# Time mixing and channel mixing in one pipeline: where the receptance, the first keys and the norm statistics stand in the order

### What is the reference?

```python
x = inputs
h = _ln(x, ln1_g, ln1_b)
h1 = _time_shift(h)
xk = h * tm_mix_k + h1 * (1.0 - tm_mix_k)
xv = h * tm_mix_v + h1 * (1.0 - tm_mix_v)
xr = h * tm_mix_r + h1 * (1.0 - tm_mix_r)
k = xk @ tm_Wk
v = xv @ tm_Wv
r = xr @ tm_Wr
wkv = _wkv(k, v, -jnp.exp(time_decay), time_first)
x = x + jax.nn.sigmoid(r) * wkv @ Wo
h = _ln(x, ln2_g, ln2_b)
h1 = _time_shift(h)
xk = h * cm_mix_k + h1 * (1.0 - cm_mix_k)
xr = h * cm_mix_r + h1 * (1.0 - cm_mix_r)
kc = jnp.square(jax.nn.relu(xk @ cm_Wk))
rc = jax.nn.sigmoid(xr @ cm_Wr)
return x + rc * (kc @ cm_Wv)
```

### Which lines change?

It reorders the same work on three engines.

- TensorE: all transposes of the second norm come first, then the receptance of both sequences, then the transposes of the third norm of both, then the first two key blocks of both. Before, receptance and second-norm transposes alternated by sequence, as did third-norm transposes and keys. The receptance now goes to bank 0, behind the transposes that `h2_cols` is read from, so it waits for `h2_ready`; the router's logits, in the same bank, wait for `r_done`, and the keys no longer do.
- ScalarE: both `h2_cols`, then the third norm of sequence 1, then `shares(0)`, the copies `xa_cols`, and both `r_tanh`. Before, `h2_cols` and `r_tanh` alternated, then `shares(0)`, then the third norm. In `shares` the four Relus come first, then a wait for all of them, then the three exponentials.
- VectorE: the spread of a statistic follows its `bn_stats` at once, behind a wait for VectorE's own work; before, one other step stood between them. `gate_values` is part of `second_sum`; the three norms share one `moments` tile for each sequence.

The diff, cut where only brackets and indents move:

```diff
-        moments = {k: bufs(f"moments_{k}", [P, NT, 6]) for k in (1, 2, 3)}
+        moments = bufs("moments", [P, NT, 6])
...
-                    for u in range(U):
-                        if "M" in parts:
-                            if "C" in parts and follows(c):
-                                pe.wait_ge(R["rc_done"][u], c)
-                            mixed_columns(bank(u, 3, 0, T), h1_cols[u], "tm_Wr", 0, D
-                                          ).then_inc(R["r_ready"][u], 1)
-                        if "C" in parts:
+                    if "C" in parts:
+                        for u in range(U):
                             pe.wait_ge(R["normed2_ready"][u], c * NT + NT)
                             turn(bank(u, 0), normed2[u], R["turned2"][u])
-                    for u in range(U):
-                        if "R" in parts:
+                    if "M" in parts:
+                        for u in range(U):
+                            if "C" in parts:
+                                pe.wait_ge(R["h2_ready"][u], c + 1)
+                            mixed_columns(bank(u, 0, 0, T), h1_cols[u], "tm_Wr", 0, D
+                                          ).then_inc(R["r_ready"][u], 1)
+                    if "R" in parts:
+                        for u in range(U):
                             pe.wait_ge(R["normed3_ready"][u], r * NT + NT)
                             turn(bank(u, 2), normed3[u], R["turned3"][u])
-                        if "C" in parts:
+                    if "C" in parts:
+                        for u in range(U):
                             pe.wait_ge(R["h2_ready"][u], c + 1)
-                            if "M" in parts:
-                                pe.wait_ge(R["r_done"][u], m + 1)
                             for k in (0, 1):
                                 channel_keys(u, k, bank(u, 3, k * T, (k + 1) * T))
                     if "R" in parts:
                         for u in range(U):
                             pe.wait_ge(R["xa_cols_ready"][u], r + 1)
+                            if "M" in parts:
+                                pe.wait_ge(R["r_done"][u], m + 1)
...
-                        below(TAKE_OUT, -1.0, 0.0)
-                        below(TAKE_STATE, -1.0, U_PLUS_W)
-                        below(KEEP_STATE, 1.0, MINUS_U_W)
-                        act.wait_ge(R["args_ready"][u], m * 4 + 2)
+                        act.wait_ge(R["args_ready"][u], m * 4 + 4)
                         act.activation(take[u][:, :, 1, :], below_peak[u][:, 0:2, :], ACT.Exp, scale=-1.0
                                        ).then_inc(R["exps_ready"][u], 1)
-                        below(KEEP_OUT, 1.0, 0.0)
-                        act.wait_ge(R["args_ready"][u], m * 4 + 3)
...
-                    for u in range(U):
-                        if "C" in parts:
+                    if "C" in parts:
+                        for u in range(U):
                             act.wait_ge(R["turned2"][u], c + 1)
                             act.activation(h2_cols[u][:, 1:T + 1], bank(u, 0, 0, T), ACT.Identity,
                                            bias=vec(V_B2), scale=vec(V_G2)).then_inc(R["h2_ready"][u], 1)
-                        if "M" in parts:
-                            act.wait_ge(R["r_ready"][u], m + 1)
-                            act.activation(r_tanh[u][:, :], bank(u, 3, 0, T), ACT.Tanh, scale=0.5
-                                           ).then_inc(R["r_done"][u], 1)
+                    if "R" in parts:
+                        normalise(3, r, 1, gated, normed3)
                     if "M" in parts:
                         shares(0)
                     if "R" in parts:
-                        normalise(3, r, 1, gated, normed3)
                         for u in range(U):
                             act.wait_ge(R["turned3"][u], r + 1)
...
+                    if "M" in parts:
+                        for u in range(U):
+                            act.wait_ge(R["r_ready"][u], m + 1)
+                            act.activation(r_tanh[u][:, :], bank(u, 0, 0, T), ACT.Tanh, scale=0.5
+                                           ).then_inc(R["r_done"][u], 1)
...
                     for j in range(NT):
-                        q.step(dve.bn_stats(moments[k][u][:, j, :], src[u][:, j, :]))
-                    return q.n
-
-                def spread(q, k, u, taken):
-                    settle(dve, q.sem, q.turn * q.per_turn + taken, vec_passed)
+                        q.step(dve.bn_stats(moments[u][:, j, :], src[u][:, j, :]))
+                    settle(dve, q.sem, q.turn * q.per_turn + q.n, vec_passed)
...
+                    dve.wait_ge(R["x1_ready"][u], m + 1)
...
                     if "M" in parts:
-                        dve.wait_ge(R["x1_ready"][0], m + 1)
-                        summed0 = stats(qm, 2, x1, 0)
-                        first_sum(qm, m, 1)
-                        if "R" in parts:
-                            places(r)
-                        spread(qm, 2, 0, summed0)
-                        dve.wait_ge(R["x1_ready"][1], m + 1)
-                        summed1 = stats(qm, 2, x1, 1)
-                    if "C" in parts:
-                        gate_values(qc, c, 1)
-                    if "M" in parts:
-                        spread(qm, 2, 1, summed1)
+                        for u in range(U):
+                            first_sum(qm, m, u)
+                            if u == 1 and "R" in parts:
+                                places(r)
+                            stats(qm, 2, x1, u)
                         qm.close()
                     if "C" in parts:
-                        gated1 = second_sum(qc, c, 1)
-                        spread(qc, 3, 1, gated1)
+                        second_sum(qc, c, 1)
                         qc.close()
```

23 lines of the change are left out of this document (7 added, 16 removed).

### What does the profiler show before the change?

One profiled execution on the slowest core, in us unless ns is written; L12 is line 12 of the kernel. 1 busy time (PEld: TensorE's weight loads), 2 busy tenths in 40 slices (PEclk: granted clock), 3 DMA queues, 4 the chain that ended last, 5 costly groups with the idle time before them and its releaser, 6 DMA issues.

```text
span 713.0 us, 14924 instructions
## 1 busy us (share of the span) xinstructions
PE 633.4 (89%) x4107; PEld 522.3 (73%) x4108; DVE 470.3 (66%) x1518; ACT 366.8 (51%) x818; POOL 272.0 (38%) x574
## 2 busy tenths in 40 slices
PE   4498898889875399999988999999999999999995
PEld 3387797779764299999934678777777777877773
DVE  4888888889733355545425677778777777777742
ACT  3477768777734244454401455455554555545542
POOL 2315556756365421112044333344433443332201
PEclk9699999999987599999999999999999999999998
DMA  5081111111101577777400000000000000000000
GB/s 144 15 245 54 42 48 59 59 52 37 60 31 44 184 238 253 225 244 227 125 23 12 4 5 17 16 15 15 15 15 15 15 7 8 15 16 8 8 9 15
DMA packets 39458, 46.99 MB, mean 66 GB/s; under 512 B 5184, under 2 KB 31104, under 8 KB 39424
## 3 DMA queue, kind: packets, MB, share of 16 engines
q1 hardware_dynamic: 35520, 39.50, 18.0%
q0 software_dynamic: 3328, 6.82, 3.1%
q10 hardware_dynamic: 576, 0.26, 0.1%
HBM read 34.58 MB, written 7.80 MB: 59 GB/s over the span
## 4 chain that ended last, share of the span: by engine, by line
PE 38%; DVE 8%; issue 2%; POOL 1%; ACT 1%; DMA 0%; DVEq 0%; POOLq 0%; ACTq 0%
PE banks L1401 8%; PE banks L1407 5%; PE banks L1523 5%; PE banks L1536 4%; PE banks L1435 4%; PE banks L1421 3%; DVE token_peak L1782 2%; PE banks L1383 2%; PE banks L1467 1%; PE banks L1501 1%; PE banks L1529 1%; PE banks L1457 1%; DVE moments_e L1690 1%; PE banks L1427 1%; DVE summed_e L1775 1%
## 5 line engine op out<-in xcount | busy, mean ns | idle before, releaser
L439 PE MATMUL banks<-xg_cols,w 128*128 128x128 f32 x624 | 77.8, 279 | 0.0
L439 PEld LDWEIGHTS banks<-xg_cols,w 128*128 128x128 f32 x624 | 74.4, 196 | 0.2 <-issue 0.2
L497 DVE SCALAR_TENSOR_TENSOR hidden<-banks,b_cols,gate 128x128 f32<-128x128 f32 x156 | 43.9, 344 | 46.4 <-ACT gate L466 46.4
L466 ACT ACTIVATE gate<-banks,b_cols 128x128 f32<-128x128 f32 x156 | 44.5, 368 | 54.9 <-PE banks L439 54.9
L1407 PE MATMUL banks<-ffn_w,act_cols 128*128 128x128 f32 x512 | 66.2, 278 | 0.7 <-ACT act_cols L1558 0.7
L1407 PEld LDWEIGHTS banks<-ffn_w,act_cols 128*128 128x128 f32 x512 | 60.6, 192 | 7.9 <-issue 6.4
L1401 PE MATMUL banks<-slots_cols,ffn_w 128*128 128x512 f32 x128 | 64.1, 606 | 0.8 <-ACT slots_cols L1573 0.8
L1558 ACT ACTIVATE act_cols<-banks 128x512 f32<-128x512 f32 x64 | 38.2, 597 | 27.3 <-PE banks L1401 27.3
L523 POOL DMA_DIRECT2D xg<-sorted_x x40 | 21.9, 547 | 79.3 <-PE banks L448 61.0
L617 PE MATMUL banks<-consts,normed 128*128 128x128 f32 x96 | 18.9, 308 | 31.7 <-ACT normed L750 31.6
L1624 POOL TENSOR_TENSOR rstd_b<-mean_var_b,eps 128x2 f32<-128x2 f32 x16 | 3.1, 195 | 106.2 <-DVE mean_var_b L1693 106.2
(11 more groups left out here) (242 smaller groups left out, 1628.4 us busy)
## 6 DMA issues: line engine op xcount, KB each, us to landing
w<-w_dram SPq DMA_DIRECT2D x39, 512.0 KB, 4.5
xg<-sorted_x POOLq DMA_DIRECT2D x40, 64.0 KB, 4.0
sorted_y<-y_rows SPq DMA_DIRECT2D x39, 64.0 KB, 3.4
x_in_rows<-x_dram SPq DMA_DIRECT2D x16, 128.0 KB, 2.3
x_res<-x_dram SPq DMA_DIRECT2D x16, 128.0 KB, 2.2
xa<-normed SPq DMA_DIRECT2D x16, 128.0 KB, 2.1
stage<-normed SPq DMA_DIRECT2D x16, 128.0 KB, 2.1
out_dram<-final SPq DMA_DIRECT2D x16, 128.0 KB, 1.8
```

The costliest lines, as they stand in the source:

```text
L439: last = pe.matmul(bank(u, k, c * P, (c + 1) * P), w1[parity][u][:, lo:lo + P], xg_cols[u][:, :], start=True, stop=True)
L466: act.activation(gate[u][:, c, :], bank(u, 2, c * P, (c + 1) * P), ACT.Sigmoid, bias=b1_cols[:, bass.ds(e1 * GC + XC + c, 1)]).then_inc(ga ...
L497: last = dve.scalar_tensor_tensor(hidden[u][:, c, :], bank(u, 1, c * P, (c + 1) * P), b1_cols[:, bass.ds(e1 * GC + c, 1)], gate[u][:, c, : ...
```

### How long did it take before?

| | us |
|---|---|
| median of 3 runs | 717.41 (715.91 to 718.39) |
| the profiled execution | 714.66 |
| its span, first to last instruction | 713.0 |
| mean granted clock of TensorE | 0.957 of full |
| PE busy | 633.4 (89%) |
| DVE busy | 470.3 (66%) |
| ACT busy | 366.8 (51%) |
| POOL busy | 272.0 (38%) |

### Did it help?

Run time went down by 0.56%.

Beside 15 executions of the kernel before (median 716.65 us), 15 of the changed kernel had a median of 712.7: a ratio of 0.9944, 95% interval 0.9929 to 0.9958, or 4.0 us less. The forecast was 7.6 less. In a second job six executions gave 0.9916 (0.9889 to 0.9943), 5.8 us less by the medians. The profiled execution took 711.84 with a span of 710.2 (713.0 before).

A forecast was written before the change was run, and what follows sets the result against it. The prediction took the loop turn's ring through TensorE, with its 2.50 us hole, as binding; -6.0 - 2.7 + 1.1 = -7.6 from the profiled 714.66 gave 707.1, or 709.8 us as median, range 705 to 718.

The forecast's parts named there:

- The rings: Two dependency loops per loop turn, through TensorE or VectorE; TensorE's, with a 2.50 us hole, bound the old 23.53 us turn.
- VectorE's ring: Loop through `shares(0)`, its exponentials, `take` and VectorE's chain to the gate; forecast to bind after the change, gate at S+16.92.
- S: Start of ScalarE's second pair of the second norm, released by GpSimd's third `rstd` link; each turn is timed from it.
- The full turns: Six loop turns of the mixing layer, 143.96 us before; forecast 138.0, a gain of 6.0.
- I take 23.0: Chosen turn length in us, from a range of 22.8 to 23.16, counting overlaps of instructions on ScalarE and VectorE.
- the -4.3 with two stretches: Alternative six-turn gain in us if two turns still run a stretch at half clock; -6.0 was without stretches.
- Rival 3: GpSimd's links get longer, VectorE's second gated sum excluding the third link; 712.2 us, or 715.8 if twice; chance 0.06.
- Rival 1: No change: every turn gets a half-clock stretch on TensorE, 1.68 us each, turn 24.0, total 715.8 us; chance 0.14.
- rival 2: Slower: the half-clock stretch also covers receptance, transposes and first keys, costing up to 4.0 us a turn; chance 0.12.
- The first stages: Two stages ahead of the full turns, `shares(0)` earlier there: 2.7 us less, bounds -3.1 and -1.2.
- The last stage: Stage without time mixing behind the turns: keys wait for ScalarE's third norm, 1.1 us lost (0.9 to 1.7).
- What follows the layer follows its end, so a shift there arrives whole: Behind the mixing layer, its forecast gain of 7.6 us was to reach the total time undiminished.

The follow-up runs named there:

- norm and stages: Kernel before with ScalarE's third norm of sequence 1 ahead of `shares(0)`, and the changed `shares`/`r_tanh`/receptance order in the two first time-mixing stages; 0.9870, 709.15 us.
- two Relus: Changed kernel with the former inside of `shares`: the first exponential waits for two Relus, not four; ratio to the kernel before 0.9911, 711.08 us.
- old last stage: Changed kernel with sequence 1's third-norm transposes behind the first keys again, in the stage without time mixing; ratio to the kernel before 0.9921, 711.97 us.
- old inside: Changed kernel with the former `shares`, statistics and key order in the stage without time mixing; ratios to the kernel before 0.9891 and 0.9867, 709.57 and 708.59 us.
- norm only: Kernel before with one ScalarE move, the third norm of sequence 1 ahead of `shares(0)`; ratio to the kernel before 0.9940.
- receptance early: Changed kernel with receptance ahead of the second norm's transposes, in a free half of bank 2, and keys and `r_tanh` moved; ratio to the kernel before 0.9963.
- shares first: From old inside: `shares(0)` and first Relu ahead of the third norm, receptance ahead of second norm, both keys ahead of third-norm transposes; ratio to kernel before 0.9938.

### Why was the prediction right, and where it was off?

The direction and its reason held, the size was half.

- *The rings.* Right: the 2.50 went, VectorE's ring took over. Forecast and measured, from S: `shares(0)` 2.69 and 2.64, exponential 1.56 and 1.54 behind it, take 4.90 and 4.84, gate 16.92 and 16.77. TensorE's own, forecast at 16.1, comes to 16.77 - 0.9 = 15.9. That the working's sum of 23.16 is the measured turn to the hundredth is luck: the gate came 0.15 earlier than in the sum, and from gate to S it took 6.39 and not 6.24, 0.15 more.
- *The full turns: the mis-sized term.* -6.0 was forecast, -3.2 measured (143.96 to 140.79; -3.4 in the second pair). The steps that failed are "I take 23.0" and the choice of no half-clock stretch. Measured: six times 23.0 is 138.0; 6 x 0.16 = 1.0 came on top because the turn is 23.16, as what the overlaps saved ahead of the gate went on the third link (0.45 instead of 0.22); 2 x 0.67 = 1.3 from two stretches; 0.4 came from the first turn, where VectorE stood 0.46 between its gate and its gated sum, 0.1 from the last. The text had the -4.3 with two stretches beside it and should have taken that: two of six was what the trace showed.
- *Rival 3* was thus part of the truth, once a turn. The Trainium skill, page "SBUF — State Buffer", section "Who interferes with whom", has this exclusion; the trace agrees, the `shift` from 126.38 ends at 126.83, behind VectorE's sum (126.32 to 126.74), and with the sum elsewhere it takes 0.22.
- *Rival 1* came true in two turns of six, at 23.83 each (24.0 forecast); *rival 2* in none: a stretch cost TensorE 1.55 at the value products, and it had 0.9 to spare.
- *The first stages*, -2.7: single traces gave 57.36 and 55.61 after 58.58 and 59.45, 2.5 on the mean, and norm and stages bears out that it is the order's doing. In the profiled pair only 1.2 was left of it: 0.95 of the missing 1.5 is keys and values, which ran longer at half clock (30.67 to 36.05, 5.4; 31.45 to 35.88, 4.4, before).
- *The last stage*, +1.1 (0.9 to 1.7): +1.7 and, in the second traces, +1.4. The step, keys that wait for ScalarE, held (S+3.52 for S+1.84).
- *What follows the layer follows its end, so a shift there arrives whole*: true in the profiled pair (rest 469.0 and 468.4), but not in general; the rest moved between 468.4 and 472.1 with the late stretches.

The sum with measured terms, on the mean of two traces each, is -2.5 - 3.3 + 1.5 = -4.3, beside 4.0 less by the medians of the first job and 5.8 less by those of the second.

That the change's other parts were needed for the gain is what I had wrong without saying it: a single move gives the full turns more than the whole change does, and the Relu order (0.39 a turn), the statistics (0.14) and the keys in the last stage (some 1.8) each took something back in the layer. What stays open is why the totals of two Relus and old last stage show nothing of their shorter layers: their profiled executions had the late stretches in the dear places, but whether most of the others did, no run shows. The trace of the changed kernel beside them is of its fastest execution there (709.75, median 711.25), while theirs (711.20 and 712.31) lie near their medians (711.08 and 711.97), so a part of the difference in the rest may lie in which execution was profiled.

### What carries over to other kernels?

When a late instruction holds two engines in a ring, move that one instruction first and look at it alone: whatever waited on the late engine moves up as well, and the rest of a larger reorder may cost more than it brings. Price a moved group by where its operands will then be ready, not by the distance from S that it has now. A gain ahead of a long TensorE-bound part is read at the boundary (when the experts start) as well as in the total, since half-clock stretches behind it moved the rest by some 3 us either way here.

### What did the runs show of the hardware?

A half-clock stretch in a turn cost TensorE some 1.6 us, and where it fell changed between executions of one kernel: the kernel before had its two in the turns from 81.78 and 177.34 once, in those from 59.45 and 154.66 the other time, each behind a hole of 2.19 or 2.50 that the other turns had too. The Trainium skill, page "TensorE: Matmul & The Clock Gate", section "What's actually happening", says that the gate's phase is not tied to the start of a kernel; the two traces of the kernel before agree. The order of work has its part all the same: the changed kernel and old inside had their stretches in the same turns both times, and norm only, norm and stages, receptance early and shares first had none in the six turns. I had read one trace's stretches as the kernel's.
